# ScalarE's order inside the expert loop: the SiLU ahead of the next weight copy

## The chip, the cores and the metric

The kernel runs on one core of one Trainium2 chip. Its engines are TensorE (PE in the rows, with PEld for its weight loads), VectorE (DVE), ScalarE (ACT), GpSimd (POOL) and SyncE (SP), which only issues transfers here. Each engine works through its own instruction stream in order; semaphores tie the streams together. The metric is the device time of one execution in microseconds, as the median of several runs.

## The reference, cut to what matters

The program is a small transformer on 16 x 256 = 4096 tokens of width 128: attention, a quantised feed-forward part, windowed attention, and a mixture of experts, in six phases. The change touches only the mixture of experts, which runs twice (phases `moe0` and `moe1`). For each token it picks 2 of 8 experts, and each expert computes

```
h = silu(x @ w_gate[e]) * (x @ w_up[e])      # 128 -> 512, twice
y = h @ w_down[e]                            # 512 -> 128
out = sum over the two chosen experts of weight * y
```

all in float32.

## The kernel before, in words

In each mixture-of-experts phase (class `Moe`) the pairs of token and expert are sorted by expert and cut into tiles of 128 rows. Every tile has one expert, whose number stands in `eid`. There are `NS` = 72 tiles that count, and the software pipeline runs a little past them (tiles 72 and 73). The work on one tile `n` is spread over four engines:

- GpSimd gathers the 128 rows of the tile into `xs` by an indirect DMA (L1227), and later scatters the result `ys` (L1236).
- TensorE transposes `xs` into PSUM (L980), multiplies by the gate weights and by the up weights (both L990, 4 calls each, recorded as 8 matmuls each), and later by the down weights (L1010, 8 recorded matmuls).
- ScalarE copies the tile's gate and up weights, 128 x 1024 numbers, from the resident table `wgu` into `wst` (`weights`, L1039; `wst` is a part of the buffer `pt`, so the rows call it `pt<-wgu`); copies the transposed tile from PSUM to `xTs` (`xT`, L1045); and computes the SiLU of the gate product from PSUM into `sgs` (`silu`, L1050, `pt<-PS`). Ahead of each weight copy it reads the expert's number from `eid` into a register (L1036, a TENSOR_LOAD on its sequencer).
- VectorE multiplies the SiLU by the up product (`h`, L1114), and copies the result out of PSUM (L1122).

In TensorE's stream the pass `i` of the loop is: gate of tile i+1, up of tile i+1, transpose of tile i+2, down of tile i. The gate of tile n waits for three things: `xTs` of tile n (`s_xT`), `wst` of tile n (`s_wst`), and the SiLU of tile n-2 (`s_silu`), which frees the PSUM bank. In ScalarE's stream the pass `i` is `weights(i + 2)`, `silu(i + 1)`, `xT(i + 2)`. `weights(n)` waits for the up product of tile n-2, which frees half of `wst`; `silu(n)` waits for the gate product of tile n and for `h` of tile n-2; `xT(n)` waits for the transpose of tile n. ScalarE's loop has four such passes in one body (`RING` = 4), and 18 bodies in a phase; TensorE's has 24 in one body (`UN` = 24). The first two weight copies, the first two `xT` and the first `silu` stand ahead of the loop. Nothing but the order in the code decides the order on an engine.

Of the kernel before, what the change touches and what calls it, by code (L numbers as in the profile page):

```python
# [53 lines left out]
def ds(start, n):  # L54
    return slice(start, start + n) if isinstance(start, int) else bass.ds(start, n)
# [92 lines left out]
class Stats:  # L148
# [29 lines left out]
    def scalar(self, eng, phase):  # L178
        k = self.k
        eng.wait_ge(self.var, phase + 1)  # L180
        k.nc.scalar.activation(k.std[:, :], k.veps[:, :], ACT.Sqrt).then_inc(self.std, 1)
# [712 lines left out]
class Moe:  # L894
# [120 lines left out]
    def scalar(self, eng):  # L1015
        k, s = self.k, self.k.nc.scalar
        for g in range(NG):
            eng.wait_ge(self.s_xnT_ps, g + 1)
            if g >= 4:
                eng.wait_ge(self.s_lg_ps, g - 3)  # L1020
            s.activation(k.xnTg[g % 4], k.PS[:, g % 4, :], ACT.Copy).then_inc(self.s_xnT, 1)
        eng.wait_ge(self.s_lg, 1)
        s.activation(k.ex[:, :, :], k.lg[:, :, :], ACT.Exp).then_inc(self.s_e, 1)
        for g in range(NG):
            eng.wait_ge(self.s_eq, g + 1)
            if g >= 2:
                eng.wait_ge(self.s_list_ps, g - 1)
            for r in range(2):
                rows = slice(r * GT, r * GT + GT)
                last = s.activation(k.hota[:, g % 2, rows, NL:2 * NL], k.eqa[:, g % 2, rows, :], ACT.Copy,  # L1030
                                    scale=k.lists[:, P + NL + r:P + NL + r + 1])
            last.then_inc(self.s_part, 1)
        eng.sem_inc(self.s_silu, CR)

        def weights(n, p, back):
            e = s.value_load(k.eid[0:1, ds(n, 1)], min_val=0, max_val=NE - 1)  # L1036
            if back:
                eng.wait_ge(self.s_up_ps, n - 1)
            s.activation(k.wst[:, 1 - p, :, :], k.wgu[:, :, ds(e, 1), :].squeeze(2), ACT.Copy).then_inc(self.s_wst, 1)  # L1039

        def xT(n, p, back):
            eng.wait_ge(self.s_xT_ps, n + 1)
            if back:
                eng.wait_ge(self.s_up_ps, n - 1)
            s.activation(k.xTs[:, p, :], k.PS[:, 7 * p, 0:P], ACT.Copy).then_inc(self.s_xT, 1)  # L1045

        def silu(n, p):
            eng.wait_ge(self.s_gate_ps, n + 1)
            eng.wait_ge(self.s_h, n - 1 + CR)
            s.activation(k.sgs[:, p, :], k.PS[:, 1 + 2 * p, :], ACT.Silu).then_inc(self.s_silu, 1)  # L1050
        eng.wait_ge(self.s_eid, 1)
        weights(0, 0, False)
        eng.wait_ge(self.s_list_ps, NG)
        weights(1, 1, False)
        xT(0, 0, False)
        xT(1, 1, False)
        silu(0, 0)
        with eng.Fori(0, NS // RING) as m:
            for u in range(RING):
                i, p = RING * m + u, u % 2  # L1060
                weights(i + 2, p, True)
                silu(i + 1, 1 - p)
                xT(i + 2, p, True)

        for g in range(NG):
            eng.wait_ge(self.s_ga[g % RING], self.ga0 + 16 * (g // RING) + 16)
            for j in range(GT):
                for r in range(2):
                    y, t = k.yr[:, g % RING, j, r, :], g * GT + j
                    last = s.activation(y, y, ACT.Copy, scale=k.wt[:, r, t:t + 1])  # L1070
            last.then_inc(self.s_scaled, 1)
# [499 lines left out]
```

## Time and profile before

| what | value |
|---|---|
| median of 3 runs | 1527.95 us (1525.52 to 1528.99) |
| the profiled execution's own time | 1528.99 us |
| its span, first to last instruction | 1527.3 us |
| mean granted TensorE clock | 0.876 |
| TensorE matmul busy | 1166.0 us (76%) |
| VectorE busy | 997.7 us (65%) |
| ScalarE busy | 787.2 us (52%) |
| GpSimd busy | 592.1 us (39%) |

The shares are means over six phases with different limits. The two expert loops stand at 681 to 886 us and at 1292 to 1496 us of the span. The chain that ended last is followed back from the last instruction, so its lines say which work set the end. The end of a matmul in the rows is modelled; its start is recorded. "issue" as a releaser means that the engine waited for nothing that the profile shows as another engine's work.

### The profile page before, as it was taken

The page shows a single profiled execution, that of the slowest core. Times are in us where ns is not written, and L with a number is a line of the kernel's source. Part 1 is how long each engine was busy: PE and PEld are TensorE (multiplying, and loading weights), DVE is VectorE, ACT ScalarE, POOL GpSimd, SP SyncE. Part 2 cuts the span into 40 slices and gives each one's busy share as a digit, 9 for nine tenths or more (in the row PEclk, how much of TensorE's full clock was granted, in tenths as well). Part 3 has the DMA queues.
Part 4 walks back from the last instruction along what each step waited for, and adds up shares of the span by engine and source line. Part 5 has one row for each costly group of instructions (what it writes and reads, how often), then busy time and mean ns, then how long its engine had stood idle before and what let it go on. Part 6 is the DMA issues. An engine that isn't in the chain of part 4 may idle for free.

```text
span 1527.3 us, 34396 instructions
## 1 busy us (share of the span) xinstructions
PE 1166.0 (76%) x11393; PEld 901.6 (59%) x11394; DVE 997.7 (65%) x1974; ACT 787.2 (52%) x1333; POOL 592.1 (39%) x859
## 2 busy tenths in 40 slices
PE   0577559999984776549999914899998654999991
PEld 0355336666652555539999912455554353999991
DVE  5799769898955998573333356888997357333333
ACT  0444216555663443236666661567666523666666
POOL 2122122121200222016676723566766301667671
PEclk9999659999997998559999966899999855999996
DMA  8000023322210000101111133343243010111115
GB/s 255 19 1 0 1 49 58 53 55 55 51 24 1 1 0 1 55 9 46 47 48 46 47 123 56 58 78 65 56 83 58 2 56 9 46 47 48 47 47 178
DMA packets 161960, 75.58 MB, mean 49 GB/s; under 512 B 126540, under 2 KB 153941, under 8 KB 161877
## 3 DMA queue, kind: packets, MB, share of 16 engines
q1 hardware_dynamic: 152404, 55.06, 16.4%
q0 software_dynamic: 9472, 19.42, 4.3%
q8 instruction: 51, 0.84, 0.2%
q14 instruction: 33, 0.26, 0.1%
HBM read 28.69 MB, written 15.86 MB: 29 GB/s over the span
## 4 chain that ended last, share of the span: by engine, by line
PE 53%; DVE 24%; issue 7%; ACT 6%; DMA 3%; POOL 3%; SPq 2%; DVEq 1%; POOLq 0%; ACTq 0%
PE PS L990 17%; PE PS L1010 8%; PE PS L656 4%; PE PS L358 3%; DVE sg L790 2%; PE PS L638 2%; PE PS L622 2%; PE PS L575 2%; DVE m L790 2%; PE PS L950 2%; PE PS L610 1%; ACT pt L1070 1%; SPq L882 1%; DVE q_amax L266 1%; DMA qT<-qs 1%
## 5 line engine op out<-in xcount | busy, mean ns | idle before, releaser
L990 PE MATMUL PS<-xTs,pt 128*128 128x128 f32 x2336 | 287.7, 277 | 0.0
L715 ACT ACTIVATE pt<-PS 128x768 f32<-128x768 f32 (+1 forms) x256 | 227.6, 917 | 111.2 <-PE PS L638 59.4
L990 PEld LDWEIGHTS PS<-xTs,pt 128*128 128x128 f32 x2336 | 276.0, 194 | 0.0
L1114 DVE TENSOR_TENSOR pt<-pt,PS 128x512 f32<-128x512 f32 x146 | 100.4, 687 | 240.4 <-PE PS L990 210.9
L1227 POOL DMA_INDIRECT xs<-rows,src x152 | 147.3, 969 | 193.3 <-DVE src L1108 147.6
L1039 ACT ACTIVATE pt<-wgu 128x1024 f32 x148 | 156.2, 1057 | 93.2 <-issue 84.2
L1236 POOL DMA_INDIRECT outs<-ys,dst x144 | 142.0, 986 | 85.6 <-DVE ys L1122 78.5
L790 DVE TENSOR_REDUCE m<-PS 128x4 f32<-128x1024 f32 x128 | 149.2, 1217 | 12.9 <-PE PS L575 12.3
L1010 PE MATMUL PS<-wdn,pt 128*128 x1152 | 152.2, 275 | 0.0
L1010 PEld LDWEIGHTS PS<-wdn,pt 128*128 128x128 f32 x1152 | 140.0, 192 | 0.0
L575 PE MATMUL PS<-tables 64*128 64x128 bf16 (+2 forms) x1536 | 132.0, 251 | 0.0
L790 DVE TENSOR_REDUCE sg<-PS 128x6 f32<-128x768 f32 x128 | 117.6, 952 | 18.8 <-PE PS L575 18.0
L358 PE MATMUL PS<-wguT,xqT 128*128 128x352 f32 x256 | 104.8, 563 | 18.1 <-ACT xqT L403 15.0
L312 POOL TENSOR_TENSOR xhq<-q_mg,fscale 128x256 f32<-128x256 f32 (+1 forms) x32 | 31.5, 1002 | 161.4 <-DVE q_mg L288 156.7
L656 PE MATMUL PS<-pt,v 128*32 128x256 f32 (+1 forms) x1408 | 86.3, 364 | 3.7 <-ACT wraw L721 2.7
L358 PEld LDWEIGHTS PS<-wguT,xqT 128*128 128x128 f32 x256 | 55.9, 230 | 55.5 <-ACT xqT L403 27.3
L863 POOL TENSOR_SCALAR_AFFINE_SELECT pt<-pt 128x256 f32<-128x256 f32 x128 | 54.0, 422 | 88.4 <-ACT pt L715 86.5
L342 PE MATMUL PS<-wdT,hqT 128*128 128x128 f32 (+1 forms) x384 | 54.0, 293 | 43.4 <-ACT hqT L418 43.4
L1050 ACT ACTIVATE pt<-PS 128x512 f32<-128x512 f32 x146 | 86.3, 591 | 0.3
L622 PE MATMUL PS<-kT,qT 64*128 64x128 bf16 (+1 forms) x704 | 68.3, 275 | 19.5 <-DMA qT<-qs 6.9
L342 PEld LDWEIGHTS PS<-wdT,hqT 128*128 128x128 f32 (+1 forms) x384 | 47.5, 199 | 51.8 <-ACT hqT L418 35.3
L575 PEld LDWEIGHTS PS<-tables 64*128 64x128 bf16 x1536 | 73.0, 98 | 7.7
(228 smaller groups left out, 2120.2 us busy)
## 6 DMA issues: line engine op xcount, KB each, us to landing
pt<-outs SPq DMA_DIRECT2D x16, 512.0 KB, 5.0
rows<-qT SPq DMA_DIRECT2D x12, 256.0 KB, 2.4
xs<-rows,src POOLq DMA_INDIRECT x152, 2.5
outs<-ys,dst POOLq DMA_INDIRECT x144, 2.3
wgu<-in_L_ffn_w_gate SPq DMA_DIRECT2D x1, 2048.0 KB
wgu<-in_L_ffn_w_up SPq DMA_DIRECT2D x1, 2048.0 KB
wdn<-in_L_ffn_w_down SPq DMA_DIRECT2D x8, 256.0 KB
qT<-hqT SPq DMA_DIRECT2D x128, 4.0 KB
```

What stands on the lines that cost most here:

```text
L342: last = t.matmul(k.PS[:, 7, j * D:(j + 1) * D], k.hqT[0:w, j, c, :], k.wdT[0:w, c, :], start=c == 0, stop=c == 2)
L358: last = t.matmul(k.PS[:, bank + j, 0:I0], k.xqT[:, j * P:(j + 1) * P], k.wguT[:, w, :], start=True, stop=True)
L575: last = t.matmul(cols(k.PS[:, self.bank + u, :]), k.eye2[rows, e, :], table[rows], start=False, stop=e == 1, skip_group_check=True)
L656: last = t.matmul(k.PS[32 * u:32 * u + 32, 0, col:col + n], k.v[p][:, kb, g, :], k.pt[:, (2 * a + u // 2) % 4, u % 2, c:c + n], start=kb = ...
L715: s.activation(k.pt[:, a % 4, :, 0:w], k.PS[:, self.bank:self.bank + 2, 0:w], ACT.Exp, scale=self.scale).then_inc(self.s_p, 1)
L790: v.tensor_reduce(out, src, AX.X, ALU.max).then_inc(self.s_nat_read, 1)
L990: last = t.matmul(k.PS[:, 1 + 2 * p + w, c * P:(c + 1) * P], k.wst[:, 1 - p, w, c * P:(c + 1) * P], k.xTs[:, p, :], start=True, stop=True)
L1010: last = t.matmul(k.PS[:, 6, 0:D], k.hs[:, p, c * P:(c + 1) * P], k.wdn[:, ds(e, 1), c, :].squeeze(1), start=c == 0, stop=c == FC - 1)
L1039: s.activation(k.wst[:, 1 - p, :, :], k.wgu[:, :, ds(e, 1), :].squeeze(2), ACT.Copy).then_inc(self.s_wst, 1)
L1114: v.tensor_tensor(k.hs[:, p, :], k.sgs[:, p, :], k.PS[:, 2 + 2 * p, :], ALU.mult).then_inc(self.s_h, 1)
L1227: g.indirect_dma_start(k.xs[:, i % RING, :], None, k.rows[:, :], bass.IndirectOffsetOnAxis(ap=k.src[:, i:i + 1], axis=0)).then_inc(self.s_ ...
L1236: g.indirect_dma_start(k.outs, bass.IndirectOffsetOnAxis(ap=k.dst[:, i:i + 1], axis=0), k.ys[:, u, :], None).then_inc(self.s_st[u], 16)
```

## The change

In ScalarE's loop body the SiLU of tile i+1 now stands ahead of the weight copy of tile i+2 instead of behind it. The waits that each step carries are unchanged.

```diff
         with eng.Fori(0, NS // RING) as m:
             for u in range(RING):
                 i, p = RING * m + u, u % 2
+                silu(i + 1, 1 - p)
                 weights(i + 2, p, True)
-                silu(i + 1, 1 - p)
                 xT(i + 2, p, True)
```

ScalarE's stream before, from the head of the loop of `moe0`. L1058 is the loop itself, L1036 the register load of the expert's number with the register instructions around it (ISA), L1039 the weight copy, L1050 the SiLU, L1042 and L1038 index arithmetic, L1045 the copy of the transposed tile.

```order
390 L1058 ISA
391 L1036 TENSOR_LOAD eid
392 L1036 ISA x2
393 L1038 REGISTER_ALU
394 L1039 ISA [waits moe0_up_ps]
395 L1039 ACTIVATE pt<-wgu 128x1024
396 L1050 ACTIVATE pt<-PS 128x512 [waits moe0_h,moe0_gate_ps]
397 L1042 REGISTER_ALU
398 L1045 ACTIVATE xTs<-PS 128x128 [waits moe0_up_ps,moe0_xT_ps]
```

The same place of ScalarE's stream now:

```order
390 L1058 ISA
391 L1050 ACTIVATE pt<-PS 128x512 [waits moe0_h,moe0_gate_ps]
392 L1036 ISA
393 L1036 TENSOR_LOAD eid
394 L1036 ISA x2
395 L1038 REGISTER_ALU
396 L1039 ISA [waits moe0_up_ps]
397 L1039 ACTIVATE pt<-wgu 128x1024
398 L1042 REGISTER_ALU
399 L1045 ACTIVATE xTs<-PS 128x128 [waits moe0_up_ps,moe0_xT_ps]
```

The SiLU with its wait for the gate product moved to the head of the pass, and the register load and the weight copy, which were ahead of that wait, are now behind it. The streams of the other engines are the same instruction for instruction; the waits that TensorE has on ScalarE stand here, at the head of one pass of its loop:

```order
1410 L990 MATMUL PS<-xTs,pt 128x128 [waits moe0_silu,moe0_wst,moe0_xT]
1411 L990 MATMUL PS<-xTs,pt 128x128 x3
1412 L990 MATMUL PS<-xTs,pt 128x128 [waits moe0_h]
1413 L990 MATMUL PS<-xTs,pt 128x128 x3
1414 L977 ISA
1415 L979 REGISTER_ALU [waits moe_loaded_2]
1416 L980 MATMUL PS<-ident,xs 128x128 [waits moe0_xT]
```

The first four calls are the gate, the next four the up product, the last the transpose of the tile after; all of this is in the same place before and now.

## Rows read from the trace of the kernel before

**Rows 1.** The page: the chain that ended last, by engine and line.
```profile
PE 53%; DVE 24%; issue 7%; ACT 6%; DMA 3%; POOL 3%; SPq 2%; DVEq 1%; POOLq 0%; ACTq 0%
PE PS L990 17%; PE PS L1010 8%; PE PS L656 4%; PE PS L358 3%; DVE sg L790 2%; PE PS L638 2%; PE PS L622 2%; PE PS L575 2%; DVE m L790 2%; PE PS L950 2%; PE PS L610 1%; ACT pt L1070 1%; SPq L882 1%; DVE q_amax L266 1%; DMA qT<-qs 1%
```

**Rows 2.** Busy time by window: us, PE, PEld, DVE, ACT, POOL, clock, DMA, GB/s.
```profile
681.00:886.00 205.00, 204.64 (x1817) 204.46 (x1817) 71.14 (x145) 135.60 (x219) 140.63 (x144) 0.99 0.16 47
1292.00:1496.00 204.00, 204.00 (x1814) 204.00 (x1814) 70.56 (x144) 135.59 (x219) 139.75 (x144) 0.99 0.16 47
```

**Rows 3.** Timeline: start us, us, engine, line, operation, tiles, count [idle before].
```profile
761.82 0.27 PE L980 MATMUL PS<-ident,xs 128*128 128x128 f32 x1
...
762.13 0.28 ACT L1045 ACTIVATE xTs<-PS 128x128 f32<-128x128 f32 x1 [0.41 <-PE PS L980]
...
762.82 1.95 PE L990 MATMUL PS<-xTs,pt 128*128 128x128 f32 x16
...
763.31 1.06 ACT L1039 ACTIVATE pt<-wgu 128x1024 f32 x1 [0.91 <-issue]
...
764.27 0.58 ACT L1050 ACTIVATE pt<-PS 128x512 f32<-128x512 f32 x1
...
764.61 0.27 PE L980 MATMUL PS<-ident,xs 128*128 128x128 f32 x1
...
764.92 0.28 ACT L1045 ACTIVATE xTs<-PS 128x128 f32<-128x128 f32 x1
765.04 0.69 DVE L1114 TENSOR_TENSOR pt<-pt,PS 128x512 f32<-128x512 f32 x1 [1.73 <-ACT pt L1050]
...
765.61 0.61 PE L990 MATMUL PS<-xTs,pt 128*128 128x128 f32 x4
765.73 1.06 ACT L1039 ACTIVATE pt<-wgu 128x1024 f32 x1 [0.54 <-issue]
```

**Rows 4.** Groups by line of the whole program: busy us, mean ns, idle before.
```profile
L1039 ACT ACTIVATE pt<-wgu 128x1024 f32 x148 | 156.2, 1057 | 93.2 <-issue 84.2 <-DVE eid L1214 6.6 <-PE PS L990 2.3
...
L1050 ACT ACTIVATE pt<-PS 128x512 f32<-128x512 f32 x146 | 86.3, 591 | 0.3
```

**Rows 5.** Line L1036 on ScalarE's sequencer, whole program: ns min/median/max, first and last start.
```profile
L1036 ACTq TENSOR_LOAD <-eid x148: 273/318/482, 675.2 to 1493.0; - x148
```

**Rows 6.** The same line from 689.5 to 690.5 us, and ScalarE's timeline there.
```profile
L1036 ACTq TENSOR_LOAD <-eid x1: 396/396/396, 689.7 to 689.7; - x1
```
```profile
689.61 0.28 ACT L1045 ACTIVATE xTs<-PS 128x128 f32<-128x128 f32 x1 [0.41 <-PE PS L980]
```

**Rows 7.** The same line from 676.0 to 676.9 us, and ScalarE's timeline there.
```profile
L1036 ACTq TENSOR_LOAD <-eid x1: 281/281/281, 676.1 to 676.1; - x1
```
```profile
676.06 2.00 ACT L1039 ACTIVATE pt<-wgu 128x1024 f32 x2 [3.40 <-DVE eid L1214]
```

**Rows 8.** Timeline of other phases, where TensorE waits for a ScalarE copy.
```profile
67.87 0.38 ACT L403 ACTIVATE xqT<-PS 128x256 f32<-128x256 f32 x1 [1.92 <-PE PS L350]
...
68.31 2.63 PE L358 MATMUL PS<-wguT,xqT 128*128 128x352 f32 x8 [0.47 <-ACT xqT L403]
```
```profile
448.87 0.60 ACT L721 ACTIVATE wraw<-PS 128x512 f32<-128x512 f32 x1 [0.98 <-PE PS L656]
...
449.61 1.06 PE L664 MATMUL PS<-ident,wraw 128*128 128x128 f32 x8 [0.81 <-ACT wraw L721]
```

**Rows 9.** TensorE's sequencer in one pass: lines L974 and L1010, from 762.8 us.
```profile
L974 PEldq TENSOR_LOAD <-eid x1: 299/299/299, 762.9 to 762.9; - x1
```
```profile
L1010 PEldq FUSED_REGOPS  x4: 46/46/46, 763.7 to 764.1; - x4
```
```profile
L974 PEldq FUSED_REGOPS  x1: 42/42/42, 765.5 to 765.5; - x1
```

**Rows 10.** Busy time by window in the two attention phases; columns as in Rows 2.
```profile
440.00:460.00 20.00, 16.51 (x282) 10.55 (x278) 4.66 (x15) 14.32 (x23) 0.00 (x0) 1.00 0.02 3
945.00:965.00 20.00, 15.09 (x100) 7.52 (x99) 16.31 (x22) 5.58 (x7) 6.39 (x11) 0.60 0.40 78
```

## The prediction, made before the changed kernel ran

> **What bounds the kernel now.** I read four views in this order. The chain that ended last says which work sets the end: a quarter of the span is TensorE's matmuls in the two expert loops, 17% gate and up (L990) and 8% down (L1010), and ScalarE holds only 6% of the whole chain [rows 1]. The busy time by window says how tightly that stretch is bound: in both loops TensorE is busy for the whole window, 204.64 of 205.00 and 204.00 of 204.00 us, at a granted clock of 0.99, its 2.4 GHz level, while ScalarE is busy for 135.6 us [rows 2]. So anything that makes TensorE wait there is paid in full, and no reordering on another engine can save time there. The timeline of one pass says what slack ScalarE has [rows 3]. A gate starts at 762.82 and the next at 765.61, so a pass takes 2.79 us; the 16 matmuls of gate and up follow each other (1.95 - 0.275) / 15 = 0.112 us apart, with 0.275 us for one. Last, the waits: each gate waits for ScalarE's copy of its weights and of its transposed tile; before, these were ready at 764.37 and 765.20, that is 1.24 and 0.41 us ahead of the gate that starts at 765.61 [rows 3].
>
> **The change, step by step.** Nothing is added or removed. One wait is moved: the SiLU of tile i+1 cannot start before the gate product of tile i+1 is done, and now the register load, the weight copy of tile i+2 and, behind that, the copy of its transposed tile queue behind it on ScalarE. Both copies are what the gate of tile i+2 waits for. Before, the register load and the weight copy ran beside the down product of the tile before and beside the gate. Now there is a closed ring: gate, SiLU, register load, weight copy, tile copy, next gate. Its length, from the start of a gate's first matmul:
>
> - The gate's 8 matmuls: the last one starts 7 x 0.112 = 0.78 later and takes 0.275, so 1.06 us [rows 3].
> - From there to the start of the SiLU: 0.04 us, as from the transpose's end, 761.82 + 0.27 = 762.09, to the tile copy that waited for it and started at 762.13 [rows 3].
> - From the start of the SiLU to the start of the weight copy. The nearest rows are those where the tile copy stands ahead of the weight copy. From 764.92 to 765.73 it is 0.81 us, of which the copy itself is 0.28 and 0.53 is register work [rows 3]. Does this run beside the instruction ahead of it or behind it? The register load begins at 689.7 where a tile copy has started at 689.61 and runs until 689.89 [rows 6], and at 676.1 where a weight copy has just started at 676.06 [rows 7]; the two weight copies there take 2.00 us together, less than twice 1.057, so all of the second one's register work lay under the first. It starts with the instruction ahead of it, not at its end. A SiLU of 0.59 us [rows 4] thus hides three quarters of the 0.81, and I take 0.81.
> - From the start of the weight copy to the start of the tile copy: 0.96 us, as from 763.31 to 764.27 where an activation was ready behind the copy [rows 3].
> - The tile copy: 0.28 us [rows 3].
> - From its end to the next matmul: 0.06 us (68.25 to 68.31) to 0.14 us (449.47 to 449.61) [rows 8]; I take 0.10. Loads of the first weights that were prefetched under running matmuls are not any more; I add 0.04.
>
> The sum is 1.06 + 0.04 + 0.81 + 0.96 + 0.28 + 0.10 + 0.04 = 3.29 us, against 2.79: 0.50 us more per pass. TensorE's own work does not fill the difference, since up, transpose and down are done 2.79 us after the gate's start.
>
> How many passes pay: a phase has 73 gates in the pipeline (2336 matmuls of L990 are 2 x 73 x 16). Tiles 0 and 1 have copies from ahead of the loop, so 71 gates in each phase wait, 142 in all. Behind the last gate nothing does: the last SiLU and copies end before the last down product. 142 x 0.50 = 71 us.
>
> What comes back: VectorE's product waited for a late SiLU in one pass of four (1.73 us idle ahead of 765.04) [rows 3]. The SiLU now ends 1.69 us after the gate's start, ahead of the up product's end at 1.95, so in those passes VectorE starts about 0.2 us sooner (the up product there ended at 762.82 + 1.95 = 764.77). That is worth nothing: its reader, the down product, stands almost one pass later. The branch at the end of ScalarE's loop body, which made the weight copy 0.37 us later in one pass of four (0.91 idle instead of 0.54), now lies under the wait for the gate; that too was no loss before.
>
> TensorE's sequencer is a cost I leave at nothing. After a wait it has to issue 17 calls of gate, up and transpose (764.1 to 765.5, 1.4 us), its own register load (762.9 until the first down instruction at 763.7, at most 0.8 us) and four down calls (0.4 us) [rows 9]: 2.6 us, inside 3.29. If the down product is issued late by that, it ends up to 0.3 us later and still before the next gate; if this cover is thinner than it looks, a pass costs 0.1 us more, 14 us in all.
>
> Bounds of the one unshown term, the SiLU's start to the weight copy's: below, 0.50 (the SiLU itself, with the 0.09 us by which activations overlap); above, 0.59 + 0.53 = 1.12 (all register work behind it). That is 27 to 115 us in total.
>
> The Trainium skill bears on the register load: "DMA: Bandwidth & Descriptors", section "Latency and other measured facts", puts the floor of a tensor_load at about 600 ns. This case's 148 loads take 273 to 482 ns, 318 in the median [rows 5], so the measurement decides; by the page's figure the estimate would be 0.28 x 142 = 40 us more.
>
> The profiled execution took 1528.99 us, with a span of 1527.3; 1528.99 + 71 = 1600.0. It was the slowest of three runs and lies 1.04 above their median, so for the median I say 1599 us.
>
> **The rivals.**
>
> *The register load runs ahead of the waiting SiLU.* If ScalarE's sequencer went on to the load while the SiLU still waits for the gate, the load would be free: 0.50 in place of 0.81, a ring of 2.98 us, 142 x 0.19 = 27 us, 1555 us. Against it: the tile copy before also waited (0.41 us for the transpose), and the load behind it began only with its start, not during its wait [rows 6]. The Trainium skill states the rule for this case in "Advanced Engine Details and Errata", section "Sequencer Loop": an engine instruction is pushed into a queue and waits for its semaphores there, so the sequencer could go on. By that rule 1555 us would come out; the trace disagrees with it at this place.
>
> *All register work lies behind the SiLU.* 1.12 in place of 0.81: a ring of 3.60 us, 142 x 0.81 = 115 us, 1643 us. For it: the load in rows 7 stood behind a copy from SBUF, not behind a SiLU that reads PSUM. Against it: rows 6 is a PSUM copy too.
>
> *TensorE's clock falls.* TensorE would stand still for about 0.5 us in each 3.29. At 1.2 GHz its 25 matmuls would take 5.58 us a pass, so each such pass costs 2.29 us more; one in ten would give 32 us more, 1631, all of them 325 more, 1924. For it: a window with TensorE busy 15.09 of 20 us had a clock of 0.60. Against it: with 16.51 of 20 it was 1.00 [rows 10], and here it would be busy (2.79 + 0.16) / 3.29 = 90%.
>
> *Not slower: the ring fits under TensorE's work.* TensorE has 2.79 - 1.06 = 1.73 us of its own between the gate's end and the next gate. If the parts behind the gate took no more than that, nothing would be paid, 1528 us. That is the point from which it decides. With the free register load and both handovers at zero they still are 0.50 + 0.96 + 0.28 = 1.74, so this needs the first rival, and modelled matmul ends that are late by more than 0.15 us. Against that: waiting copies start 0.04 behind such an end, never ahead.
>
> That the change does not do what it says is excluded by ScalarE's stream.
>
> **How the numbers follow.** Forecast (ring of 3.2 to 3.4 us; 1586 to 1616): 0.83. Free load 0.05, load behind 0.05, clock 0.04, not slower 0.03. The predicted time is the forecast's, 1599 us. The range leaves out most of the rivals: 1576 to 1628, the forecast's own range with 10 us on each side for the handovers and the sequencer. This kernel's measurement can tell about 0.2% from no change; everything but the last rival lies beyond it on the slow side, so slower 0.97, same 0.02, faster 0.01.
>
> **What would show it.** In the expert loops of the changed kernel gates should start 3.2 to 3.4 us apart; ScalarE should run SiLU, weight copy, tile copy with starts 0.8 and 0.96 apart; TensorE's wait ahead of L990 should be put down to the tile copy L1045, some 0.35 us (0.50 less the 0.16 by which a matmul outlasts the spacing) in 142 places; the clock should stay at 0.99; all other phases should keep their lengths. A spacing near 2.98 or 3.60 tells which way the register load went; one near 2.79 makes the prediction wrong altogether.

## The result, and the profile after

| | before | after |
|---|---|---|
| median | 1528.22 us (1525.52 to 1528.99, 4 runs) | 1587.01 us (1584.87 to 1587.45, 4 runs) |
| profiled execution, its own time | 1528.99 us | 1589.33 us |
| its span | 1527.3 us | 1587.6 us |
| mean granted TensorE clock | 0.876 | 0.883 |
| ScalarE busy | 787.2 us | 782.1 us |

The ratio is 1.039, with a 95% interval of 1.0371 to 1.0408: 59 us slower. The profiled execution of after is not one of the four runs behind the median; it and a sixth (1590.09 us) took 2 to 3 us longer. ScalarE does the same work in slightly less busy time; the loss is waiting.

The busy time by window over the two expert loops, which now stand at 681 to 914 and 1322 to 1556 us (columns as in [rows 2]):

```profile
681.00:914.00 233.00, 221.71 (x1802) 208.18 (x1803) 70.23 (x143) 131.33 (x217) 139.48 (x143) 0.99 0.14 41
1322.00:1556.00 234.00, 222.84 (x1809) 209.30 (x1810) 70.23 (x143) 131.93 (x218) 139.75 (x144) 0.99 0.14 41
```

Both windows end one or two microseconds too early: from the first gate matmul to the last down matmul the loops take 204.4 and 204.5 us before and 234.4 and 234.8 now. Each is 30 us longer for the same matmuls (1817 and 1814 records in [rows 2]; a few fall outside the windows or are missing), and that is the whole loss of 60 us in the span. The clock is still 0.99. TensorE is no longer busy all the time: 11 us of each loop are idle by its matmuls, 25 by its weight loads. The weight loads are the better measure here: a matmul lasts 0.275 us by its modelled end and the next starts 0.112 us behind it, so 0.16 us of every stall look busy, while a load lasts 0.19 us and covers 0.08.

One pass in the timeline of after (columns as in [rows 3]):

```profile
761.85 2.05 PE L990 MATMUL PS<-xTs,pt 128*128 128x128 f32 x16
...
763.04 0.60 ACT L1050 ACTIVATE pt<-PS 128x512 f32<-128x512 f32 x1 [1.25 <-PE PS L990]
...
763.73 0.27 PE L980 MATMUL PS<-ident,xs 128*128 128x128 f32 x1
...
763.83 1.06 ACT L1039 ACTIVATE pt<-wgu 128x1024 f32 x1 [0.19 <-issue]
763.84 1.06 PE L1010 MATMUL PS<-wdn,pt 128*128 x8
763.93 0.69 DVE L1114 TENSOR_TENSOR pt<-pt,PS 128x512 f32<-128x512 f32 x1 [1.90 <-PE PS L990]
764.79 0.26 ACT L1045 ACTIVATE xTs<-PS 128x128 f32<-128x128 f32 x1
...
765.10 1.86 PEld L990 LDWEIGHTS PS<-xTs,pt 128*128 128x128 f32 x16 [0.40 <-ACT xTs L1045]
765.11 2.05 PE L990 MATMUL PS<-xTs,pt 128*128 128x128 f32 x16 [0.21 <-ACT xTs L1045]
```

Read it as a ring: the gate starts at 761.85, the SiLU waits for it and starts at 763.04, the weight copy follows at 763.83, the tile copy at 764.79, and only then can the next gate start, at 765.11. In [rows 3] the weight copy began at 763.31, half a microsecond after the gate's start at 762.82, and both copies were done before TensorE needed them. This pass is one of those at the head of ScalarE's loop body and is 3.26 us long; three of four are 3.19 to 3.20, and the 58 gates between 700 and 885 us stand 3.21 us apart on average (2.79 before).

The waits over the whole program (who waited for whom: us in total, times, longest us):

```profile
ACT pt L1050 <- PE PS L990: 181.6, 144, 2.4
...
PEld PS L990 <- ACT xTs L1045: 49.4, 142, 0.4
```

The second line did not exist before. It has exactly 142 cases, as counted in the prediction. That each is 0.35 us, as forecast too, is luck: the forecast was a stall of 0.50 less the 0.16 that a matmul covers, while this line is of the weight loads, a stall of 0.42 less 0.08. By the matmuls the idle time is 11.3 / 71 = 0.16 us a pass. The first is ScalarE standing in front of the SiLU for the gate, 1.26 us a pass, in which before it copied weights.

### The profile page after: what moved, and what is told of

Its sections match the earlier page's. It is cut to its first block, busy times and chain, and to the rows that moved or that the text cites. A ratio compares the mean times of both kernels' runs of the same rounds, so it can differ in the third digit from the quotient of the medians.

```text
span 1587.6 us, 34432 instructions
## 1 busy us (share of the span) xinstructions
PE 1202.7 (76%) x11393; PEld 912.2 (57%) x11394; DVE 997.5 (63%) x1974; ACT 782.1 (49%) x1333; POOL 592.3 (37%) x859
## 4 chain that ended last, share of the span: by engine, by line
PE 44%; DVE 29%; issue 10%; ACT 8%; POOL 3%; DMA 3%; SPq 1%; DVEq 1%; POOLq 0%; ACTq 0%
PE PS L990 19%; DVE pt L1114 5%; PE PS L656 4%; PE PS L358 2%; ACT xTs L1045 2%; DVE sg L790 2%; PE PS L638 2%; DVE m L790 2%; PE PS L622 2%; PE PS L575 2%; PE PS L950 2%; PE PS L610 1%; ACT pt L1070 1%; SPq L882 1%; DVE q_amax L266 1%
## 5 line engine op out<-in xcount | busy, mean ns | idle before, releaser
L990 PE MATMUL PS<-xTs,pt 128*128 128x128 f32 x2336 | 302.6, 284 | 22.3 <-ACT xTs L1045 7.4
L1114 DVE TENSOR_TENSOR pt<-pt,PS 128x512 f32<-128x512 f32 x146 | 100.4, 688 | 295.4 <-PE PS L990 295.4
L1050 ACT ACTIVATE pt<-PS 128x512 f32<-128x512 f32 x146 | 87.2, 597 | 181.9 <-PE PS L990 181.6
L1039 ACT ACTIVATE pt<-wgu 128x1024 f32 x148 | 156.3, 1057 | 27.3 <-issue 6.9
L1010 PE MATMUL PS<-wdn,pt 128*128 x1152 | 152.2, 275 | 0.0
L1010 PEld LDWEIGHTS PS<-wdn,pt 128*128 128x128 f32 x1152 | 140.0, 192 | 0.0
```

Of the source, the lines that this page charges most:

```text
L990: last = t.matmul(k.PS[:, 1 + 2 * p + w, c * P:(c + 1) * P], k.wst[:, 1 - p, w, c * P:(c + 1) * P], k.xTs[:, p, :], start=True, stop=True)
L1010: last = t.matmul(k.PS[:, 6, 0:D], k.hs[:, p, c * P:(c + 1) * P], k.wdn[:, ds(e, 1), c, :].squeeze(1), start=c == 0, stop=c == FC - 1)
L1114: v.tensor_tensor(k.hs[:, p, :], k.sgs[:, p, :], k.PS[:, 2 + 2 * p, :], ALU.mult).then_inc(self.s_h, 1)
```

## The experiments

Every ring below is summed from the timeline of its own run. "Load" is ScalarE's register load of the expert's number (L1036).

**The load ahead of the SiLU.**

```diff
-                silu(i + 1, 1 - p)
-                weights(i + 2, p, True)
+                e = expert(i + 2)
+                silu(i + 1, 1 - p)
+                weights(i + 2, p, True, e)
                 xT(i + 2, p, True)
```

> The changed kernel with ScalarE's register load of the expert's number ahead of the SiLU instead of behind it; nothing else is moved. Theory A (ring of gate, SiLU, register work, weight copy, tile copy, next gate; 1.19 + 0.74 + 0.965 + 0.26 + 0.06 = 3.21 us in the trace of after): the 0.74 falls to the SiLU's own 0.50 (0.597 less the 0.09 by which activations overlap), the gates stand 2.97 us apart, 142 x 0.24 = 34 us come back: 1553 us. Theory B (what the chain view of after shows: gate and up, VectorE's product L1114, tile copy, next gate; 2.07 + 0.08 + 0.70 + 0.30 + 0.06 = 3.21 us): the load is not in the ring, 1587 us.

Measured: 1551.21 us, 1.0155 of before (1.0135 to 1.0175), 36 us faster than after. Its timeline (L1053 is the SiLU there, L1042 the weight copy, L1048 the tile copy):

```profile
760.07 2.05 PE L990 MATMUL PS<-xTs,pt 128*128 128x128 f32 x16
...
761.27 0.60 ACT L1053 ACTIVATE pt<-PS 128x512 f32<-128x512 f32 x1 [1.25 <-PE PS L990]
761.76 1.05 ACT L1042 ACTIVATE pt<-wgu 128x1024 f32 x1
...
762.07 1.06 PE L1010 MATMUL PS<-wdn,pt 128*128 x8
...
762.71 0.27 ACT L1048 ACTIVATE xTs<-PS 128x128 f32<-128x128 f32 x1
763.03 1.08 PEld L990 LDWEIGHTS PS<-xTs,pt 128*128 128x128 f32 x9
```

The weight copy starts 0.49 us behind the SiLU's start instead of 0.74, and the gates stand 2.96 us apart. So the load is a part of the ring, and it is not done during the SiLU's wait unless the code puts it ahead of that wait. The VectorE theory gives 1587 us and falls. This is also the answer to the rival of the free load: 1555 us were forecast for it, and 1551 came when the code itself moved the load.

The views can mislead here. In this kernel the window from 700 to 720 us shows matmuls for all of its 20 us:

```profile
700.00:720.00 20.00, 20.00 (x171) 19.34 (x171) 6.85 (x14) 11.27 (x21) 13.35 (x14) 1.00 0.17 48
```

But it holds 171 matmuls, where the kernel before has 182 in the same window of as many busy microseconds. A full busy column of TensorE's matmuls does not say that nothing is lost; the count does, and so does the column of its weight loads (19.34 here, 20.00 before).

**A SiLU of a quarter of the columns.** The edit makes both operands of the SiLU `0:P` wide instead of 512; three quarters of the SiLU are left out.

> The changed kernel with a SiLU of 128 of the 512 columns in the expert loops (three quarters of the SiLU are left out); it should take about 0.28 us in place of 0.60. Theory A, register work runs beside the SiLU from its start: the start of the weight copy stays 0.74 us behind the SiLU's start, gates 3.21 us apart, 1587 us. Rival C, register work counts from the SiLU's end: 0.32 x 142 = 45 us faster, 1542 us. Theory B (VectorE's product in the ring): unchanged too, 1587 us.

Measured: 1585.87 us, 1.0382 of before (1.0359 to 1.0405). The SiLU took 0.28 us in place of 0.60, and nothing was gained:

```profile
761.67 0.28 ACT L1050 ACTIVATE pt<-PS 128x128 f32<-128x128 f32 x1 [1.25 <-PE PS L990]
762.46 1.06 ACT L1039 ACTIVATE pt<-wgu 128x1024 f32 x1 [0.51 <-issue]
```

The start of the SiLU and the start of the weight copy are 0.74 us apart on average over 56 passes, exactly as in after; the idle time is longer by what the SiLU is shorter. The register work counts from the SiLU's start and is the longer of the two, so the SiLU lies hidden behind it and not the other way round.

**Both together.**

> The changed kernel with the register load ahead of the SiLU and the SiLU cut to 128 of 512 columns (three quarters of it are left out). Theory A: SiLU's start to weight copy's start falls from 0.74 to about 0.2 us, the ring to 1.19 + 0.2 + 0.965 + 0.26 + 0.06 = 2.68 us, less than TensorE's own 2.79: TensorE bounds the loop again, 1528 us, no wait ahead of L990. Theory B (VectorE's product in the ring): 1587 us. If only the sum of parts is wrong, the gates show it: anything between 2.79 and 3.0 us apart.

Measured: 1526.28 us, 0.9995 of before (0.9985 to 1.0005); gates 2.79 us apart, and the weight copy 0.175 us behind the SiLU's start. The SiLU is still first in the pass. What decides is the ring's length against TensorE's own work: 1.10 + 0.175 + 0.95 + 0.26 + 0.06 = 2.55 us is below 2.79, and nothing is paid. The SiLU's length, worth nothing in the experiment before, matters once the load no longer covers it.

**The SiLU last in the pass.**

```diff
                 weights(i + 2, p, True)
-                silu(i + 1, 1 - p)
                 xT(i + 2, p, True)
+                silu(i + 1, 1 - p)
```

> The kernel before with the SiLU last in the pass: weight copy, tile copy, SiLU. Theory A: what costs is only that the weight copy stands behind the wait for the gate of its own pass; here it does not (the SiLU of one pass stands ahead of the weight copy of the next, whose gate is 5.6 us away from the SiLU's start), so gates stay 2.79 us apart and the time is that of the kernel before, 1528 us. Rival D, TensorE is sensitive to any later SiLU or to a longer distance from gate to product: slower than before, by up to 0.3 us a pass, 1571 us.

Measured: 1528.59 us, 1.0011 of before (0.9999 to 1.0022), no difference that can be told. Here the SiLU comes about 1 us later than before, and VectorE waited 205.0 us for it in 110 places (29.5 us in 17 places before), which cost TensorE next to nothing: in 65 of 70 passes of each loop the gates stand 2.79 us apart, and the other five, four of them at the turns of TensorE's own loop body, add 1 us a loop (why there is not known). A later SiLU is cheap; a weight copy behind a wait for the gate is not.

**The two copies exchanged.** SiLU, tile copy, weight copy.

> The changed kernel with the two copies exchanged: SiLU, tile copy, weight copy. Theory A: the ring becomes gate, up, transpose, tile copy, register work, weight copy, next gate: the transpose ends 2.16 us after the gate's start, the tile copy starts at 2.20, the weight copy 0.74 to 0.81 later and lasts 1.06, handover 0.06: 4.1 us, 0.89 more than after, 142 x 0.89 = 126: 1713 us. Theory B (VectorE's product, tile copy, gate; the weight copy not in the ring): near 1587 us, at most 0.3 us a pass more for the copy that is now last.

Measured: 1706.49 us, 1.1173 of before (1.1148 to 1.1197); gates 4.07 us apart.

```profile
761.06 2.02 PE L990 MATMUL PS<-xTs,pt 128*128 128x128 f32 x16 [1.03 <-issue]
...
762.92 0.27 PE L980 MATMUL PS<-ident,xs 128*128 128x128 f32 x1
...
763.23 0.28 ACT L1045 ACTIVATE xTs<-PS 128x128 f32<-128x128 f32 x1 [0.41 <-PE PS L980]
763.95 1.06 ACT L1039 ACTIVATE pt<-wgu 128x1024 f32 x1 [0.45 <-issue]
```

The ring now runs through the transpose, which stands behind the up product on TensorE: 1.86 + 0.27 + 0.04 to the tile copy, 0.72 to the weight copy, 1.06 for it, 0.10 to the next gate, 4.05 us. It is the same mechanism with a longer detour. 142 x (4.07 - 2.79) = 182 us; measured 179.

**A short product on VectorE.** The chain that ended last shows this for the kernel after (start us, us, what):

```profile
767.25 0.70 DVE pt L1114
767.95 0.04 issue
767.99 0.27 ACT xTs L1045
768.25 0.04 issue
768.30 0.38 PE PS L990
```

By that view VectorE's product L1114 holds 5% of the span, up from none among the first lines, and it seems to release the tile copy. No wait in the code links the two. The experiment cuts the product to 256 of 512 columns in the changed kernel (half of it is left out).

> The changed kernel with VectorE's product of SiLU and up on 256 of the 512 columns (half of that product is left out); it should take 0.42 us in place of 0.69. Theory A: the product is in no ring, 1587 us, gates 3.21 us apart. Theory B (the ring that the chain view of after shows, through the product L1114): 0.27 us less a pass, 142 x 0.27 = 38 us faster, 1549 us.

Measured: 1586.28 us, 1.038 of before (1.0365 to 1.0395). In its timeline the product ends at 762.58, and the tile copy starts at 763.02 all the same:

```profile
762.05 1.06 ACT L1039 ACTIVATE pt<-wgu 128x1024 f32 x1 [0.19 <-issue]
...
762.16 0.42 DVE L1114 TENSOR_TENSOR pt<-pt,PS 128x256 f32<-128x256 f32 x1 [1.90 <-PE PS L990]
763.02 0.26 ACT L1045 ACTIVATE xTs<-PS 128x128 f32<-128x128 f32 x1
```

The gates still stand 3.21 us apart. The tile copy waits for ScalarE itself; in after the product only happened to end at the same moment (767.95 and 767.99). The step through L1114 in the chain is an inference of the view and is wrong.

**The weight copy in halves.** The gate waits for the first half only, the up product for the second.

```diff
                 silu(i + 1, 1 - p)
-                weights(i + 2, p, True)
+                e = weights(i + 2, p, True)
                 xT(i + 2, p, True)
+                half(e, p, 1)
```

> The changed kernel with the weight copy in two halves: SiLU, copy of the gate's weights (512 columns), tile copy, copy of the up weights; the gate waits for the first half, the up product for the second. By slope a copy of 512 columns takes about 0.63 us, 0.54 to the next start. Theory A: ring 1.19 + 0.74 + 0.54 + 0.26 + 0.06 = 2.79 us, just TensorE's own 2.79: 1528 to 1536 us with the SiLU still first. Theory B (VectorE's product in the ring): 1587 us.

Measured: 1544.75 us, 1.0116 of before (1.0101 to 1.0131). Better than after by 42 us, but above the 1528 to 1536 expected: the gates stand 2.95 us apart, not 2.79.

```profile
763.35 0.60 ACT L1055 ACTIVATE pt<-PS 128x512 f32<-128x512 f32 x1 [0.89 <-PE PS L991]
...
764.07 0.63 ACT L1044 ACTIVATE pt<-wgu 128x512 f32 x1
...
764.15 1.06 PE L1011 MATMUL PS<-wdn,pt 128*128 x8
...
764.60 0.26 ACT L1050 ACTIVATE xTs<-PS 128x128 f32<-128x128 f32 x1
...
765.07 1.86 PEld L991 LDWEIGHTS PS<-xTs,pt 128*128 128x128 f32 x16
```

(L1050 is the tile copy there, L991 gate and up, L1011 the down product.) The tile copy ends at 764.86, but the gate's first weight load starts at 765.07, 0.21 us later, where after shows 0.05. Between these two times the trace shows two instructions of TensorE's sequencer, where after has none (ns, and the start in us):

```profile
L985 PEldq FUSED_REGOPS  x1: 41/41/41, 764.9 to 764.9; - x1
```
```profile
L986 PEldq EVENT_SEMAPHORE  x1: 51/51/51, 765.0 to 765.0; - x1
```

They come from the edit. Two copies a tile mean that the gate waits for a count of 2n + 1, which TensorE's sequencer has to compute, and in the code this wait stands behind the one for the tile copy (`s_xT`). In 55 passes between 700 and 860 us the first of the two starts 0.04 us behind the end of the tile copy, and the gate's first weight load starts 0.08 us behind the start of the second, in every one of them. The load comes 0.21 us behind the copy's end in the median, and its matmul 0.03 later. With that handover the ring closes on the measured spacing: 1.17 + 0.74 + 0.54 + 0.26 + 0.21 + 0.03 = 2.95 us.

Before the next run I read it otherwise (theory E below): that the release comes just too late for the weight load to run under the last down matmul, which starts at 764.15 + 7 x 0.112 = 764.93.

**Halves, with the load ahead of the SiLU as well.**

> The kernel of the halved weight copy with the register load ahead of the SiLU as well. The halved copy alone left the gates 2.95 us apart, 0.15 above TensorE's own 2.79, though its ring with a handover of 0.06 us adds up to 2.76. Theory E (a near miss: the tile copy ends about when the last down matmul starts, so the gate's first weight load can no longer run under it, and every pass pays that restart): 0.24 us less in the ring gives room, the gates stand 2.79 us apart, 1528 us. Theory F (the second half, its wait on TensorE or the extra instruction cost 0.15 us a pass by themselves): gates still near 2.95, 1545 us.

Measured: 1524.98 us, 0.9981 of before (0.9972 to 0.999); gates 2.79 us apart. This does not decide between theories E and F. Even with the long handover of 0.25 us the ring is now 1.09 + 0.49 + 0.52 + 0.27 + 0.25 = 2.62 us, below 2.79, so that TensorE bounds the loop and the handover costs nothing under either. Theory F's 1545 us were forecast as if its cost were paid outside the ring. What tells the two apart is in the other traces, and it speaks against theory E: in the run with the load first the tile copy ends 0.13 us after the last down matmul has started (762.98 against 762.07 + 7 x 0.112 = 762.85), later than in the halved copy, and the gate's weight load still starts 0.05 us behind the copy's end (763.03), as in after. A release during the last matmul costs nothing by itself; the two sequencer instructions do, once they stand in the ring. That is read from the traces; no run took these two instructions away alone.

The loop does not explain why this kernel came out 3 us below before: its gates have the same spacing, and the profiled executions differ in the attention phase between the loops, whose code is the same. From the end of the first loop to the start of the second it is 402.0 us here against 406.3 in before. The kernel with halves alone has 401.4 there, which is why it lost only 17 us although its loops are 11.1 and 11.4 us longer. The cause of this is not known. I count it as equal to before, not as a gain; single runs of before reach from 1522.32 to 1529.39 us in these experiments.

## Why the prediction held, and where its sizes were off

- *TensorE bounds both loops, so any stall is paid in full.* Held: 60 us more span, all of it inside the two loops (30.1 and 30.3).
- *The closed ring and its order.* Held. Five edits that change the length of the ring, two that should leave it alone and one that opens it showed the ring in the spacing of the gates, and for those where it stays above TensorE's own 2.79 us the time follows: 142 x 0.42 = 60 us for after (59 measured), 142 x 0.17 = 24 for the load first (24 measured), 182 for the exchanged copies (179). For the halves it follows in the loops alone: 142 x 0.16 = 23 us, and the two loops are 22.5 us longer, but the whole only 17, as a stretch outside them is 5 us shorter.
- *142 passes pay.* Held, by the count of waits.
- *The ring's length, 3.29 us.* Too long by 0.08; this is why the forecast of 1599 us lay 12 us above the 1587 measured. The terms as measured: gate's start to SiLU 1.19 (1.10 forecast, with 0.04 for lost prefetch kept apart); SiLU's start to weight copy 0.74 (0.81); weight copy to tile copy 0.96 (0.96); tile copy 0.26 (0.28); handover 0.06 (0.10). The terms missed in both directions: the register work was 0.07 too long, the handover 0.05 and the tile copy 0.02, and the lost prefetch, 0.06 too short, made up for part of it. The largest of these is the register work: I took one row of 0.81 from the kernel before.
- *Why 0.81 was too much.* ScalarE's register loads of before take 318 ns in the median [rows 5]; in after they take 279:

```profile
L1036 ACTq TENSOR_LOAD <-eid x148: 273/279/487, 675.3 to 1555.3; - x148
```

  The load ahead of the loop in before was short too (281 ns, [rows 7]). What makes the load longer in the old order is not settled. It is not the pair of copies around it: with the two copies exchanged the same pair stands in the ring, and there the load takes 279 ns and the copies' starts are 0.72 us apart, where in before they are 0.83 in the median. Of the other runs the one with both edits has 312 ns, the rest 278 to 280; it may depend on when the load starts against the other engines' work, and no run here varied that by itself. As to the page "DMA: Bandwidth & Descriptors" of the Trainium skill, section "Latency and other measured facts", with its floor of about 600 ns for a tensor_load: the measured loads are below it here too, 279 ns in the median and 487 at most, and the measurement decides.
- *The lost prefetch.* I added 0.04 us; 16 matmuls of gate and up take 2.05 us in place of 1.95, so it is 0.10, but it falls in the gate's part, and a handover shorter than forecast pays for half of it.
- *The load starts with the SiLU, not behind it and not during its wait.* Held on both sides: the short SiLU gained nothing (rival "all register work behind" would have made after 1643 us, and this run 45 us faster), and putting the load ahead of the wait gained 36 us (rival "load runs ahead", 1555 us, would have left nothing to gain). One limit shows in the run with the SiLU last: there the SiLU waits for the engine and hardly for a semaphore, and in most passes the load begins 0.02 us ahead of the SiLU's start. By these rows it is the semaphore wait of the activation ahead that holds the load back, not that activation's work. By the Trainium skill's "Advanced Engine Details and Errata", section "Sequencer Loop", an engine instruction waits for its semaphores in a queue while the sequencer goes on; for a register load behind a waiting activation these runs do not bear that out.
- *The clock stays up.* Held: 0.99 in both loops, although weight loads fill only 89% of the time.
- *TensorE's sequencer costs nothing.* Held for this change: with the ring at 2.96 us no extra time appeared (1.20 + 0.49 + 0.95 + 0.27 + 0.05 = 2.96). The 2.6 us added up for it were too much, though. They counted 1.4 us for issuing gate, up and transpose (17 recorded matmuls, 9 calls); in after TensorE's own register load begins 0.33 us behind the gate's first weight load in the median, so most of those 1.4 us in before were waiting. Where two sequencer instructions stood between the release and the gate, in the halved copy, it did cost: there the handover is 0.25 us in place of 0.05, and the gates stand 0.16 us further apart than TensorE's own work.
- *The earlier product on VectorE is worth nothing.* Held, by the short product and by the late SiLU.

## What to carry to other kernels

When an engine that is not the bottleneck serves the bottleneck, look in its stream for what stands behind a wait on the bottleneck's own latest result: a copy that prefetches for the next pass, moved behind such a wait, closes a ring whose whole length is then the length of a pass. Sum the ring from start to start (wait, register work, copies, handovers) and compare it with the bottleneck's own time per pass, with every instruction that the bottleneck's own sequencer has to work through behind the release: a wait for a computed count can lengthen the handover from 0.05 to 0.21 us. Count instructions per window rather than trust a full busy column, and check each step of the inferred chain against the waits in the code.

## What the runs showed of the hardware that was not expected

- Where TensorE's sequencer had to compute the count of a wait behind the wait for the tile copy, its next weight load came 0.21 us behind the copy's end instead of 0.05 (gates 2.95 us apart, where the ring with the short handover adds up to 2.76). Without such instructions it started 0.05 us behind the copy's end, also where that fell in the middle of TensorE's last matmul.
- A register load on ScalarE's sequencer began 0.08 us behind the start of a SiLU that had waited for a semaphore (after), and 0.02 us ahead of the start of one that had to wait only for the engine (the SiLU last).
- The same register load on ScalarE takes 279 ns in the median in one order and 318 in the other, for a reason that no run here shows.
- A shorter activation gains nothing where a register load stands behind it: from the start of a SiLU that had waited to the start of the weight copy it is 0.72 to 0.79 us, whether the SiLU takes 0.28 or 0.60 us.
